# Head's low half taken one head later, LN2 normalised by ScalarE, both rotation products in one operation, transposed probabilities evacuated in two parts

**Profiler page.** How to read it: one execution, slowest core, us unless ns; L and a number is a source line. 1 busy time by engine, 2 the same in 40 slices (tenths; PEclk the granted TensorE clock), 3 DMA queues, 4 the chain that set the end, 5 groups by cost and what they waited for, 6 DMA issues and landing times.

```text
span 1541.4 us, 29609 instructions
## 1 busy us (share of the span) xinstructions
PE 1318.2 (86%) x9791; PEld 900.5 (58%) x9791; DVE 1318.8 (86%) x3096; ACT 783.7 (51%) x2179; POOL 857.4 (56%) x1058
## 2 busy tenths in 40 slices
PE   3479998999889898989998899889998529999960
PEld 0136665666566565656665666666565418888850
DVE  5698898889988988998899889987787468999968
ACT  3147626743773476257526743773486234444430
POOL 0365457566756665576557576756675040156555
PEclk7799999999999999999999999999999859999985
DMA  6530040123003210411140033004231163244437
GB/s 229 170 76 1 19 100 22 32 76 90 29 8 101 62 32 21 103 44 32 54 96 18 32 84 83 25 5 111 52 138 30 58 192 93 82 130 125 128 102 269
DMA packets 78640, 121.32 MB, mean 79 GB/s; under 512 B 11695, under 2 KB 49714, under 8 KB 77372
## 3 DMA queue, kind: packets, MB, share of 16 engines
q1 hardware_dynamic: 66588, 96.18, 22.9%
q0 software_dynamic: 7680, 19.06, 3.7%
q10 hardware_dynamic: 4224, 4.19, 0.8%
HBM read 49.96 MB, written 29.57 MB: 52 GB/s over the span
## 4 chain that ended last, share of the span: by engine, by line
PE 37%; DVE 30%; ACT 11%; issue 11%; POOL 7%; DMA 2%; POOLq 1%; SPq 1%; DVEq 0%
PE ps L1234 10%; PE ps L1236 9%; PE ps L1235 9%; ACT pr L669 6%; PE ps L1330 5%; DVE qk_lo L895 5%; POOL results L621 5%; DVE negm L908 4%; DVE turn L890 3%; ACT pt_hi L676 3%; DVE pt_lo L919 2%; DVE rt L887 2%; ACT qk_hi L681 1%; DVE v_lo L900 1%; POOL carry L362 1%
## 5 line engine op out<-in xcount | busy, mean ns | idle before, releaser
L535 POOL TENSOR_TENSOR pr<-pr,rinv 128x512 f32<-128x512 f32 (+3 forms) x512 | 360.7, 734 | 257.0 <-DVE rinv L913 257.0
L669 ACT ACTIVATE pr<-ps,negm 128x512 f32<-128x512 f32 (+3 forms) x512 | 268.9, 540 | 111.8 <-DVE negm L908 111.5
L525 POOL TENSOR_TENSOR rt<-rt 128x512 f32<-128x512 f32 x160 | 216.4, 1360 | 188.6 <-DMA rt<-turn 188.0
L676 ACT ACTIVATE pt_hi<-ps 128x512 f16<-128x512 f32 (+1 forms) x384 | 174.8, 528 | 117.6 <-PE ps L1330 116.7
L655 ACT CAST qk_hi<-rt 128x512 f16<-128x512 f32 x160 | 98.8, 622 | 251.3 <-POOL rt L525 251.3
L919 DVE SCALAR_TENSOR_TENSOR pt_lo<-ps,pt_hi 128x512 f16<-128x512 f32 (+1 forms) x384 | 215.1, 593 | 10.2 <-ACT pt_hi L676 4.9
L908 DVE TENSOR_REDUCE negm<-ps 128x1 f32<-128x512 f32 (+3 forms) x512 | 221.8, 478 | 0.0
L1234 PE MATMUL ps<-qk_hi 128*128 128x512 f16 (+3 forms) x512 | 155.2, 303 | 48.4 <-ACT pr L669 43.8
L1330 PE MATMUL ps<-ident,pr 128*128 128x128 f32 x1280 | 163.5, 274 | 18.3 <-DVE pt_lo L919 13.8
L895 DVE TENSOR_TENSOR qk_lo<-rt,qk_hi 128x512 f16<-128x512 f32 x160 | 144.7, 904 | 26.6 <-ACT qk_hi L655 26.6
L1330 PEld LDWEIGHTS ps<-ident,pr 128*128 128x128 f32 x1280 | 139.3, 141 | 27.6 <-issue 15.3
(11 more groups left out here) (196 smaller groups left out, 3166.9 us busy)
## 6 DMA issues: line engine op xcount, KB each, us to landing
rt<-turn SPq DMA_DIRECT2D x320, 128.0 KB, 2.3
xt<-expert_in SPq DMA_DIRECT2D x80, 130.0 KB, 2.1
yk<-results SPq DMA_DIRECT2D x16, 512.0 KB, 6.5
stage<-w_t SPq DMA_DIRECT2D x4, 1408.0 KB
expert_in<-hm_b SPq DMA_DIRECT2D x8, 512.0 KB, 5.3
xt<-expert_in SPq DMA_DIRECT2D x32, 128.0 KB, 2.1
out<-yo ACTq DMA_DIRECT2D x8, 512.0 KB, 5.3
xs<-x SPq DMA_DIRECT2D x1, 3584.0 KB, 13.0
```

The costliest lines, as they stand in the source:

```text
L525: nc.gpsimd.tensor_tensor(rt1[:, r, :], rt1[:, r, :], rt2[:, r, :], ALU.subtract).then_inc(qk_rotated, 1)
L535: last = nc.gpsimd.tensor_tensor(p, p, rinv[:, slot, i:i + 1].to_broadcast([128, w]), ALU.mult)
L669: nc.scalar.activation(pr[:, slot, P_AT[i]:P_AT[i] + w], ps[:, bank, col:col + w], ACT.Exp, bias=negm[:, slot, i:i + 1], accum_out=rsum[:, ...
L676: nc.scalar.activation(pt_hi[:, h % 2, at:at + w], ps[:, bank, 0:w], ACT.Copy, scale=PSCALE).then_inc(probs_t_hi, 1)
```

**Old kernel.**

| what | value |
|---|---|
| median of three runs | 1540.87 us |
| the profiled execution's own time, its span | 1543.03 us, 1541.4 us |
| TensorE matmul busy, share of the span | 1318.2 us (86%) |
| VectorE busy | 1318.8 us (86%) |
| ScalarE busy | 783.7 us (51%) |
| GpSimd busy | 857.4 us (56%) |
| chain that ended last | PE 37%, DVE 30%, ACT 11%, issue 11%, POOL 7% |
| one projection phase, 764 to 825 us: PE busy, DVE busy | 56.80, 57.03 of 61.00 us |
| one attention phase, 825 to 912 us: PE, DVE, ACT busy | 80.84, 77.44, 60.47 of 87.00 us |
| granted TensorE clock in both of these stretches | 1.00 |

**Reference program.**

```python
h = _layernorm(x) * (1 + ca) + sa                  # LN1
q, k, v = h @ Wq.T, h @ Wk.T, h @ Wv.T             # 16, 4, 4 heads of 128
q, k = _rope(q), _rope(k)                          # pairs: x1*cos - x2*sin, x1*sin + x2*cos
scores = einsum('bhqd,bhkd->bhqk', q, k) / sqrt(128), causal
attn = softmax(scores)
x = x + ga * (einsum('bhqk,bhkd->bhqd', attn, v) @ Wo.T)
h = _layernorm(x) * (1 + cb) + sb                  # LN2
x = x + gb * (top-2 experts of 15, swiglu, weighted + shared expert)(h)
```

**Change tried.** It does four things.

- The low half of head h's output is taken by VectorE in iteration h+1 instead of iteration h. ScalarE takes the high half after all four exponentials of the iteration instead of before the last one. The transposes and small products for LN2, LN1 and the routing go behind the attend of the same iteration on TensorE, and their evacuations behind the high and low halves.
- LN2's normalisation, four operations of 128x256 per sequence, runs on ScalarE as x*rstd + shift; two small GpSimd operations make the shift, -mean*rstd.
- The two rotation products of a chunk are one VectorE operation of 128x1024 elements, which reads the PSUM chunk twice through a broadcast.
- The transposed probabilities go out of PSUM in two parts (1024 and 256 columns) instead of three (512, 512 and 256), on both ScalarE and VectorE. The first part is signalled after eight of the ten transposes; before, the first signal came after four.

```diff
         ropes = sb("ropes", [128, 2, S], fp32, p1)
-        turn = sb("turn", [128, RSLOTS, S], fp32, p1)
-        rt1 = sb("rt1", [128, RSLOTS, S], fp32, p1)
+        rot = sb("rot", [128, RSLOTS, 2, S], fp32, p1)
+        rt1, turn = rot[:, :, 0, :], rot[:, :, 1, :]
         rows_a = sb("rows_a", [128, 2, D], fp32, p1)
...
         SLOTS = 2
-        PTB = 3
+        PTB = 2
         AHEAD = 3
...
         PT_BANK = [(3, 0), (4, 0), (5, 0), (4, 384)]
-        PT_EVAC = [(3, 0, 512), (4, 512, 512), (5, 1024, 256)]
+        PT_EVAC = [(ps[:, 3:5, :].rearrange("p a b -> p (a b)"), 0, 1024), (ps[:, 5, 0:256], 1024, 256)]
+        PT_PART = (0, 0, 1, 0)
...
+            def mean_shift(b):
+
+                nc.gpsimd.tensor_scalar(nmean[:, :], mv[:, :, 0], -1.0, 1.0, ALU.mult, ALU.mult).then_inc(mean_negated, 1)
+                pool.wait_ge(mean_negated, b + 1)
+                pool.wait_ge(rstd_set, ln2_s(b) + 1)
+                nc.gpsimd.tensor_tensor(shift[:, :], nmean[:, :], rstd[:, :], ALU.mult).then_inc(shift_set, 1)
+
             def x_add(b, m):
...
                             inverse_std(ln2_s(b - 1))
+                            mean_shift(b - 1)
                         if h == 2 and b > 1:
...
             def transposed_p(b, h):
-                for n, (bank, at, w) in enumerate(PT_EVAC):
+                for n, (turned, at, w) in enumerate(PT_EVAC):
                     act.wait_ge(probs_transposed, (b * NH + h) * PTB + (n + 1))
-                    nc.scalar.activation(pt_hi[:, h % 2, at:at + w], ps[:, bank, 0:w], ACT.Copy,
+                    nc.scalar.activation(pt_hi[:, h % 2, at:at + w], turned, ACT.Copy,
                                          scale=PSCALE).then_inc(probs_t_hi, 1)
...
                                      scale=1.0 / PSCALE).then_inc(head_hi_set, 1)
+
+            def normalise(b, i):
+
+                act.wait_ge(rstd_set, ln2_s(b) + 1)
+                act.wait_ge(shift_set, b + 1)
+                nc.scalar.activation(xn[:, i, :], xs[:, b * TT + i, :], ACT.Identity, bias=shift[:, i:i + 1],
+                                     scale=rstd[:, i:i + 1]).then_inc(xn_set, 1)
...
                         transposed_p(b, h + 1)
+                    if h + AHEAD < NH:
+                        exps(b, h + AHEAD)
+                    head_hi(b, h)
                     if b > 0 and h in (LN2_AT, LN2_AT + 1):
...
                         rows_hi(ln1_n(b + 1), h - LN1_AT)
-                    if h + AHEAD < NH:
-                        exps(b, h + AHEAD, STRIPS[:3])
-                    head_hi(b, h)
-                    if h + AHEAD < NH:
-                        exps(b, h + AHEAD, STRIPS[3:])
+                    if b > 0 and h in (1, 2):
+                        normalise(b - 1, 2 * h - 2)
+                        normalise(b - 1, 2 * h - 1)
                     if b > 0 and h == LN2_AT + 3:
...
                                                ALU.mult, ALU.add).then_inc(ln1_done, 1)
-
-            def normalise(b, i):
-
-                dve.wait_ge(mean_var, ln2_s(b) + 1)
-                dve.wait_ge(rstd_set, ln2_s(b) + 1)
-                nc.vector.tensor_scalar(xn[:, i, :], xs[:, b * TT + i, :], mv[:, i, 0:1], rstd[:, i:i + 1],
-                                        ALU.subtract, ALU.mult).then_inc(xn_set, 1)
...
                     dve.wait_ge(qk_lo_set, N - RSLOTS + 1)
-                nc.vector.tensor_tensor(rt1[:, r, :], ps[:, chunk_bank(n), :], ropes[:, 0, :], ALU.mult)
                 if N >= RSLOTS:
                     dve.wait_ge(swapped[r], N // RSLOTS * 32)
-                nc.vector.tensor_tensor(turn[:, r, :], ps[:, chunk_bank(n), :], ropes[:, 1, :],
-                                        ALU.mult).then_inc(rope_products, 1)
+                nc.vector.tensor_tensor(rot[:, r, :, :], ps[:, chunk_bank(n), :].unsqueeze(1).to_broadcast([128, 2, S]),
+                                        ropes[:, :, :], ALU.mult).then_inc(rope_products, 1)
...
                 for n in parts:
-                    bank, at, w = PT_EVAC[n]
+                    turned, at, w = PT_EVAC[n]
                     dve.wait_ge(probs_t_hi, (b * NH + h) * PTB + (n + 1))
-                    nc.vector.scalar_tensor_tensor(pt_lo[:, h % 2, at:at + w], ps[:, bank, 0:w], PSCALE,
+                    nc.vector.scalar_tensor_tensor(pt_lo[:, h % 2, at:at + w], turned, PSCALE,
                                                    pt_hi[:, h % 2, at:at + w], ALU.mult, ALU.subtract).then_inc(probs_t_lo, 1)
...
                     if h + 1 < NH:
-                        transposed_p(b, h + 1, (0, 1))
+                        transposed_p(b, h + 1, (0,))
+                    if h + AHEAD < NH:
+                        maxima(b, h + AHEAD, STRIPS[3:])
+                    if h > 0:
+                        head_lo(b, h - 1)
+                    if h + 1 < NH:
+                        transposed_p(b, h + 1, (1,))
+                    if h + AHEAD < NH:
+                        inverse(b, h + AHEAD)
                     if before and h in (LN2_AT, LN2_AT + 1):
...
                         rows_lo(ln1_n(b + 1), h - LN1_AT)
-                    if h + AHEAD < NH:
-                        maxima(b, h + AHEAD, STRIPS[3:])
-                    if h + 1 < NH:
-                        transposed_p(b, h + 1, (2,))
-                    head_lo(b, h)
-                    if h + AHEAD < NH:
-                        inverse(b, h + AHEAD)
                     if before:
...
                             statistics(ln2_s(b - 1), (b - 1) * TT)
-                        if h in (1, 2):
-                            normalise(b - 1, 2 * h - 2)
-                            normalise(b - 1, 2 * h - 1)
                         if h == LN2_AT + 2:
...
                             rot_products(b + 1, h - (NH - NKV + 1))
+                head_lo(b, NH - 1)
...
                     bank, col = PT_BANK[j]
-                    if h > 0 and j != 3:
-                        pe.wait_ge(probs_t_lo, (H - 1) * PTB + (j + 1))
+                    if h > 0 and j in (0, 2):
+                        pe.wait_ge(probs_t_lo, (H - 1) * PTB + PT_PART[j] + 1)
                     if h == 0 and j == 2:
...
                                                    pr[:, h % GRP, at:at + 128], ident[:, :])
-                    if j != 1:
+                    if j in (3, 2):
                         last.then_inc(probs_transposed, 1)
...
                 vs = bass.ds(h // GRP * HD, HD)
-                for j in range(TT):
-                    pe.wait_ge(probs_t_lo, H * PTB + (1, 2, 3, 3)[j])
+                for j in (0, 1, 3, 2):
+                    pe.wait_ge(probs_t_lo, H * PTB + PT_PART[j] + 1)
                     at, w = PT_AT[j], 512 - 128 * j
...
                     end = split_product(ps[:, 6 + r, 128 * j:512], v_hi[:, j, vs], v_lo[:, j, vs],
-                                        pt_hi[:, r, a], pt_lo[:, r, a], j == 0, j == TT - 1)
+                                        pt_hi[:, r, a], pt_lo[:, r, a], j == 0, j == 2)
                 end.then_inc(pv_product, 1)
...
                         transpose_p(b, h + 1)
+                    if before and 0 <= h - LN2_AT - 1 < 2:
+                        pe.wait_ge(rows_t_lo, ln2_n(b - 1) * 2 + h - LN2_AT)
+                    if before and h == LN2_AT + 3:
+                        pe.wait_ge(route_step, (b - 1) * ROUTE + 1)
+                    if before and h == LN2_AT + 6:
+                        pe.wait_ge(running_counts, b + 1)
+                    if after and 0 <= h - LN1_AT - 1 < 2:
+                        pe.wait_ge(rows_t_lo, ln1_n(b + 1) * 2 + h - LN1_AT)
+                    attend(b, h)
                     if ln2 or ln1 or before and h in (LN2_AT + 2, LN2_AT + 5):
...
                         count(b - 1)
-                    if before and 0 <= h - LN2_AT - 1 < 2:
-                        pe.wait_ge(rows_t_lo, ln2_n(b - 1) * 2 + h - LN2_AT)
-                    if before and h == LN2_AT + 3:
-                        pe.wait_ge(route_step, (b - 1) * ROUTE + 1)
-                    if before and h == LN2_AT + 6:
-                        pe.wait_ge(running_counts, b + 1)
-                    if after and 0 <= h - LN1_AT - 1 < 2:
-                        pe.wait_ge(rows_t_lo, ln1_n(b + 1) * 2 + h - LN1_AT)
-                    attend(b, h)
                 if after:
...
```

More of the change, by code:

```diff
@@ L123, in adaln_moe_kernel @@
         vare = sb("vare", [128, TT], fp32, p1)
+        nmean = sb("nmean", [128, TT], fp32, p1)
+        shift = sb("shift", [128, TT], fp32, p1)
         cst = sb("cst", [128, 2, TT], fp32, p1)
@@ L214, in adaln_moe_kernel @@
         xn_set = sem("xn_set")
+        mean_negated, shift_set = sem("mean_negated"), sem("shift_set")
         ln1_scaled, ln1_done = sem("ln1_scaled"), sem("ln1_done")
```

**Effect.** New time over old: 1.042, so slower.

The changed kernel takes 1605.15 us, the median of four runs (1596.18 to 1615.12), against 1540.8 us: a ratio of 1.042, 95% interval 1.0346 to 1.0495. It is slower by 64 us, and was forecast to be faster by 26. The profiled execution took 1598.8 us.

A forecast was written before the change was run, and what follows sets the result against it. VectorE was taken to bound projection phases, and ScalarE the early attention iterations, with TensorE on the path at row transposes and VectorE at routing. 1540.9 - 16 (projections) - 12.6 (attention) = 1512, taken as 1515 us, range 1498 to 1535.

The forecast's parts named there:

- With this work behind the attend: Attention, four iterations with row transposes, TensorE on the path: fall from 5.46 towards 5.1 us, 1.2 us per sequence.
- The routing iterations: Attention phase, routing iterations: they stay VectorE's and lose about 0.1 us each.
- The early iterations: Attention, 5.15 us through ScalarE: high half fills 1.09 us wait, eight transposes add 0.44; gain about 0.1 us per iteration.
- The strongest way to the other side: ScalarE's attention loop lengthens: later first part unhidden, 0.44 us per iteration, 42 us; about 1567 us; slower by over 0.2%: 0.09.
- The single rotation operation: Projection phases, VectorE's path: 0.16 us for each of 17 chunks, 2.0 us counted per phase, 16 us over eight.
- LN2's normalisation on ScalarE: Attention phase: the four LN2 normalisations should fit what is left of ScalarE's wait for transposes.

**Why the prediction was wrong.**

The main cause of the 64 us: the low half of a head's output, put off by one iteration, stands in VectorE's list behind the low half of the first part of the transposed probabilities, and TensorE, in order, waits for it ahead of work that writes the PSUM bank which the low half reads: ahead of the row transposes (LN2's and LN1's) 41.3 us in 28 waits, ahead of the routing counts 23.5 us in 7, and 11.3 us in 8, seven of them ahead of the routing logits. Before, it had not waited for this low half at all. With nothing but that low half moved to the head of VectorE's iteration, the kernel took 1556.8 us instead of 1605.2: 48 of the 64 us. The changed kernel had two runs at 1596 and 1599 us and two at 1612 and 1615 us with a lower clock; reckoned from the faster two it is 41 of 57 us.

Two parts of the change make this together. In the kernel before, the later low half alone cost 14 us, the two-part evacuation alone 31, and together they cost more than their sum. The low half can be taken only when the first part is done, and with two parts that comes later: it starts after eight transposes instead of four (0.44 us), and VectorE's work on it starts after 1.03 us of ScalarE instead of 0.6. So the wait ahead of the row transposes is 1.48 us each, and 0.62 to 0.64 with three parts. With the evacuation back in three parts the changed kernel took 1551.0 us. The two kernels that each lack one of the pair stand 9 and 26 us above the kernel before; they both have the rotation's gain of about 5, so by simple addition both parts would cost some 40 us, and it is 64. The counts' wait is not part of this: it is 3.4 us with three parts too, since there the routing's own VectorE work and the maxima stand ahead of the low half as well.

Point by point:

- "With this work behind the attend", the iterations with row transposes "should fall towards 5.1 us". This is the step that failed. TensorE was taken to be what they wait for, and to go straight from the attend to the row transposes; the wait that the code puts ahead of them, for the previous head's low half, was not looked up against that low half's new place. They took 6.69 us instead of 5.46. With the low half first on VectorE iterations 4 and 5 took 5.17 and 5.30 us, so the step was right about TensorE and failed on the wait alone. The forecast also took all four such iterations of a sequence at 5.46 us; iteration 10 took 7.4 us before in most sequences.
- The routing iterations (6 to 9) were to lose 0.1 us each. This failed by the same wait: iteration 6 took 6.83 us instead of 5.20, since the logits wait 1.45 us, and iteration 9 took 8.48 instead of 6.71, since the counts wait 3.4 us (before, 1.2 us for the routing's marks). With the low half first they took 5.60 and 7.05.
- The early iterations were to gain 0.1 us, since the high half moves into ScalarE's wait and pays for the later first part. They took 5.17 us against 5.15. The mechanism is right: with two parts and the high half at its old place they took 5.35, so the whole reordering is worth 0.18 us. But it does not pay for the later first part: iteration 7, without side work, took 5.17 us against 4.97. With the reordering alone it took 4.80, while iterations 2 and 3 stayed at 5.15, for there the chain runs over VectorE's own list: these iterations had two limits, and the forecast counted one.
- The strongest way to the other side was named as ScalarE's loop, 0.44 us in each iteration if the late first part was not hidden. The two-part evacuation alone shows that mechanism: ScalarE waits 1.53 us instead of 1.09, most iterations get longer by 0.2 to 0.4 us, 31 us in all, not 42. In the changed kernel the iterations without the new wait show at most 0.2 us of it, so this way was half of the cause at most, and what it joined with was missed.
- The single rotation operation was to give 16 us, 2.0 in each of eight projection phases. Its size was right (1.22 us), but with it alone in the kernel before the time fell by 5 us. The forecast read one phase (764 to 825 us), and that was one of the three of seven in which VectorE was on the path. In such a phase the stretch from the last transposes to the residual shortened from 56.2 to 55.2 us, after which 92% of the chain is matmuls; in the other four the matmuls were on the path before the change, and from the last transposes to the next sequence's first there was 0.06 us to gain (58.65 to 58.59). TensorE's busy time was 55.22 us of 56.20 in the first kind: the limit was in view and taken too lightly. The Trainium skill, "Perfetto Trace Analysis", section "Identifying the Most-Contended Engine", warns that matmul busy time is no good measure of how near TensorE is to its limit, and names the matmuls' arithmetic against the peak, and the busy share of weight loads, as the better signs. By the weight loads (36 us of 55) TensorE would have seemed to have room; this trace disagrees with that sign for this stretch, and the chain decides it.
- LN2's normalisation on ScalarE was to fit what is left of its wait. It does: 1.1 us in two iterations, with 0.2 to 0.4 us of waiting left behind it, and those iterations last as long as the one without it (5.17 and 5.18 us). No run has this part alone; the kernel with two parts, one rotation operation and LN2 on ScalarE took 1569.6 us, the one with two parts alone 1573.3.

A smaller second effect comes with the waits: TensorE's clock. In one sequence of the changed kernel the granted clock was 0.97 and it took 154.7 us, where others at 1.00 took 150.2 us. The windows of both (span, busy us, and the clock as the third number from the end):

```profile
395.20:549.90 154.70, 136.35 (x998) 91.31 (x999) 126.69 (x249) 81.56 (x217) 92.32 (x111) 0.97 0.19 50
...
701.40:851.50 150.10, 132.16 (x998) 88.73 (x998) 124.36 (x248) 81.47 (x217) 90.74 (x111) 1.00 0.20 51
```

The three sequences below full clock take 3.1, 4.5 and 1.3 us more than the others, 9 of the 56 us by which the span grew. In the two kernels with the later low half and three parts the clock fell behind the counts' wait in all seven sequences (iteration 9 took 9.2 to 10.3 us, against 8.47 in the changed kernel at full clock). By that difference some 10 us of the 14 us that the later low half alone cost are clock, an estimate.

What stays open is the 14 us that are left once the low half stands first; no run told their parts, and none put the low half first with three parts. The traces show where some of it lies. An iteration without side work takes 5.17 us instead of 4.97, and TensorE's wait for the low half of the transposed probabilities ahead of the next transposes sums to 19.8 us in every kernel with two parts and to 13.7 or 13.8 us in those with three: both go with the two parts. Iterations 8 and 9 take 7.00 and 7.05 us instead of 6.63 and 6.71, and do not get longer with two parts alone (6.56 and 6.64), so this goes with the new order, and its cause is not shown.

**What to carry to other kernels.**

Putting an operation off by a stage is not free because its own consumer is a stage away: list every wait on its semaphore, those of side work that borrows the same buffer too, and ask what now stands ahead of the operation in its engine's list. Try the deferred operation first in the next stage, where its input is there already; here that gave back 48 of 64 us, though the kernel stayed 14 us slower than before. Merging two evacuations into one saves a little overhead, but delays the first signal and everything behind it; where a loop waits for that signal, as here, the merge can cost more than it saves: 0.06 us less work on ScalarE per head, 0.44 us more of waiting. And read more than one stage of a kind before saying which engine binds it: here three of seven projection phases were VectorE's and four TensorE's.

**What the runs showed of the hardware.**

That a wait for VectorE can also cost clock, in some sequences and not in others that run the same code, was unexpected. The timeline of TensorE ahead of and behind the counts' wait in the sequence at 0.97:

```profile
463.04 0.38 PE L1246 MATMUL ps<-pt_lo,v_hi 128*128 128x512 f16 x1
...
467.98 0.19 PE L1427 MATMUL ps<-hot,upper 128*128 128x15 f16 x1 [3.36 <-DVE qk_lo L936]
...
468.75 0.63 PE L1246 MATMUL ps<-qk_lo,qk_hi 128*128 128x512 f16 x1
469.18 0.63 PE L1247 MATMUL ps<-qk_hi,qk_lo 128*128 128x512 f16 x1
```

Behind the idle 3.36 us the matmuls of 512 columns start 0.43 us apart instead of 0.22, the lower of the two levels (1.2 instead of 2.4 GHz), until about 474 us. The Trainium skill, "TensorE: Matmul & The Clock Gate", Part 1, describes the two levels and that idle time throttles the engine; the trace agrees, 0.43 against 0.22 us. In the next sequence the same wait of 3.36 us left the matmuls 0.22 us apart, and its clock fell elsewhere, behind the 2.40 us that TensorE waits ahead of the second head's transposes; in the last three full sequences both waits stand and the clock stays at 1.00. Over all the kernels, the same wait did not always have the same end. Behind the 2.40 us the clock fell in 2 of 7 sequences of the changed kernel, in 4 with the low half first, in 5 with two parts alone and in all 7 without the later low half; behind the 1.7 us that this wait lasts with three parts it fell in none. Behind the counts' 3.4 us it fell in 2 of 7 sequences of the changed kernel and in all 7 of both kernels with the later low half and three parts. One of the places behind the 2.40 us, in the changed kernel:

```profile
408.07 1.66 PE L1341 MATMUL ps<-ident,pr 128*128 128x128 f32 x10 [2.40 <-DVE pt_lo L931]
409.52 0.63 PE L1245 MATMUL ps<-pt_hi,v_hi 128*128 128x512 f16 x1
409.95 0.63 PE L1246 MATMUL ps<-pt_lo,v_hi 128*128 128x512 f16 x1
```

The changed kernel's runs spread over 19 us (1596 to 1615) and the mean clock of the slower ones was lower (0.936 and 0.939 against 0.949); those of the kernel before spread over 1.3 us beside them, and over 6 and 8 us in the two later sets.
